# Delta layer of a four-layer network: chunk matrices fetched during the input phase, one block for inversion and recurrence, shifted values copied earlier

**Profiler page.** How to read it: one execution, slowest core, us unless ns; L and a number is a source line. 1 busy time by engine, 2 the same in 40 slices (tenths; PEclk the granted TensorE clock), 3 DMA queues, 4 the chain that set the end, 5 groups by cost and what they waited for, 6 DMA issues and landing times. The chain is left out here.

```text
span 5741.3 us, 109449 instructions
## 1 busy us (share of the span) xinstructions
PE 4466.9 (78%) x39865; PEld 2819.1 (49%) x39865; DVE 3847.6 (67%) x9051; ACT 2404.3 (42%) x4553; POOL 1819.3 (32%) x2360
## 2 busy tenths in 40 slices
PE   4699999688850965676956589999565999788998
PEld 3122222366520964444844344544344777566776
DVE  6688888676967434886778567776685555585553
ACT  3488887411520124441022256666322444223443
POOL 2455553111446001332144344443343110262110
PEclk9699999988975568666978689999777999888999
DMA  1222221000342443000000123321000000000001
GB/s 43 52 52 50 47 49 37 6 2 9 133 133 55 131 111 84 33 28 11 1 0 0 30 53 58 59 55 38 1 0 20 1 0 0 1 1 1 0 0 30
DMA packets 211004, 202.78 MB, mean 35 GB/s; under 512 B 26115, under 2 KB 188543, under 8 KB 209967
## 3 DMA queue, kind: packets, MB, share of 16 engines
q1 hardware_dynamic: 210607, 197.46, 14.6%
HBM read 119.15 MB, written 72.88 MB: 33 GB/s over the span
## 5 line engine op out<-in xcount | busy, mean ns | idle before, releaser
L534 DVE TENSOR_REDUCE rotary_maxima<-rotary_ps_s 128x1 f32<-128x512 f32 x1024 | 643.8, 682 | 119.0 <-PE rotary_ps_s L697 117.1
L534 DVE TENSOR_REDUCE alibi_maxima<-alibi_ps_s 128x1 f32<-128x128 f32 (+3 forms) x1024 | 451.3, 484 | 232.2 <-PE alibi_ps_s L705 225.6
L782 ACT ACTIVATE rotary_probs<-rotary_ps_s 128x512 f32<-128x512 f32 x1024 | 552.5, 597 | 128.2 <-PE rotary_ps_s L721 125.8
L2200 DVE SCALAR_TENSOR_TENSOR x<-moe_ps_out,moe_weights,x 128x128 f32 (+1 forms) x1024 | 285.6, 344 | 457.8 <-PE moe_ps_out L2241 430.2
L2241 PEld LDWEIGHTS moe_ps_out<-w_moe_w,moe_hidden 128*128 128x128 f32 x4096 | 495.0, 192 | 108.2 <-issue 80.4
L2241 PE MATMUL moe_ps_out<-w_moe_w,moe_hidden 128*128 128x128 f32 x4096 | 500.6, 275 | 0.0
L2290 ACT ACTIVATE moe_hidden<-moe_ps_hidden,w_moe_b 128x512 f32<-128x512 f32 x512 | 345.5, 687 | 360.1 <-PE moe_ps_hidden L2228 348.0
L2228 PE MATMUL moe_ps_hidden<-moe_z,w_moe_w 128*128 128x512 f32 x1024 | 488.3, 599 | 0.0
L782 ACT ACTIVATE alibi_probs<-alibi_ps_s 128x512 f32<-128x512 f32 (+3 forms) x1024 | 394.7, 441 | 213.5 <-PE alibi_ps_s L729 210.3
L217 POOL TENSOR_TENSOR moe_rstd<-moe_meanvar,eps 128x4 f32<-128x4 f32 x64 | 12.7, 199 | 907.4 <-DVE moe_meanvar L190 907.4
L697 PE MATMUL rotary_ps_s<-rotary_k_stack,rotary_q_stack 64*128 64x512 bf16 x1024 | 251.0, 404 | 51.2 <-DMA rotary_k_stack<-rotary_parts 26.6
(11 more groups left out here) (489 smaller groups left out, 10369.5 us busy)
## 6 DMA issues: line engine op xcount, KB each, us to landing
rotary_parts<-rotary_part SPq DMA_DIRECT2D x96, 128.0 KB, 2.1
rotary_q_stack<-rotary_parts SPq DMA_DIRECT2D x192, 64.0 KB
rotary_k_stack<-rotary_parts SPq DMA_DIRECT2D x192, 64.0 KB
convolve_bands<-in_filters SPq DMA_DIRECT2D x192, 64.0 KB, 2.6
alibi_parts<-alibi_part SPq DMA_DIRECT2D x96, 128.0 KB, 2.3
alibi_q_stack<-alibi_parts SPq DMA_DIRECT2D x192, 64.0 KB
alibi_k_stack<-alibi_parts SPq DMA_DIRECT2D x192, 64.0 KB
delta_kq<-convolved SPq DMA_DIRECT2D x16, 512.0 KB, 3.4
```

The source lines that it names most:

```text
L534: v.tensor_reduce(maxima[:, blk, 2 * pair + two:2 * pair + two + 1], ps_s1[(j - 1 + u) % 3][:, 0:keys_of(blk)], AXIS.X, ALU.max).then_inc( ...
L782: nc.scalar.activation(probs[u % 8][:, 0:T - lo], ps_s2[(j - 2 + u) % 3][:, 0:T - lo], ACT.Exp).then_inc(s.exp_made, 1)
L2200: v.scalar_tensor_tensor(xb, ps_out[e % 2][:, b:b + 1, :], weights[par][:, b, e:e + 1], xb, ALU.mult, ALU.add).then_inc(s.added, 1)
```

**Old kernel.**

- times of three runs: 5741.13, 5736.31, 5753.84 us (median 5741.13)
- the profiled execution, its own time: 5743.12 us
- its span, first to last instruction: 5741.3 us
- mean granted TensorE clock: 0.853 of full speed
- PE busy: 4466.9 us (78%)
- DVE busy: 3847.6 us (67%)
- ACT busy: 2404.3 us (42%)
- POOL busy: 1819.3 us (32%)
- delta layer, first three phases and convolutions: about 1400 to 2229 us of the span

**Reference program.**

```python
A = jnp.where(tril_strict, kb @ jnp.swapaxes(k, -1, -2), 0.0)     # one 32x32 matrix per chunk and head
inv = solve_triangular(eye + A, eye, lower=True)
u = inv @ v
w = inv @ kb
def step(S, xs):                                                  # over the 16 chunks of a sequence
    q_i, k_i, u_i, w_i = xs
    attn = jnp.where(tril, q_i @ jnp.swapaxes(k_i, -1, -2), 0.0)
    u_adj = u_i - w_i @ S
    o_i = q_i @ S + attn @ u_adj
    S = S + jnp.swapaxes(k_i, -1, -2) @ u_adj
    return (S, o_i)
short, long_, wide = fir(v, fir_s), fir(v, fir_l), fir(v, fir_wd) # causal filters of 3, 31 and 64 taps
```

**Change tried.**

- `units`, a tensor of 32 KB a partition, lives through the first four phases. During the input phase SP fetches `a` of each finished sequence into it, two transfers a sequence, one round behind the stores; the stores are written without a loop for that.
- `delta_inverse` is gone as a phase. Its work stands at the head of the recurrence's block. The zeroing of `inv` is divided between DVE and POOL, and the ones are written by two fills of DVE.
- kq, vb and ku of the first quarter are loaded while the inversion runs. `inverseT` is stored in two halves of four transfers; the first half holds the chunks of quarters 0 and 1, whose inverses are loaded back after it lands. The second ring buffer of kq, ku and vb lies in the space of `inv`, so the rest of quarter 1 is loaded after the second half has landed.
- State, `o_hc` and `o_cm` become single; the transposition of a quarter waits for the output store of the quarter before it.
- `early` lies in `units` and is filled during the recurrence, after the loads of quarter 1 and ahead of those of quarter 2.

```diff
@@ l1_attn
-        with nc.sbuf_tensor("v_reversed", [P, seqs * BLK, C], F32) as k.vrev:
+        with nc.sbuf_tensor("v_reversed", [P, seqs * BLK, C], F32) as k.vrev, nc.sbuf_tensor("units", [P, seqs * BLK * C], F32) as k.units:
             delta_inputs(k, spare)
-            delta_inverse(k, spare)
             delta_recurrence(k, spare)
@@ delta_inputs, SP
+            def load_units(i, par):
+                sp.wait_ge(stored[par], 16 * 6 * (i // 2 + 1))
+                for half in range(2):
+                    far = d["a"][i, :, half * T // 2:(half + 1) * T // 2].rearrange("(h i) t -> h i t", h=GH)
+                    sp.dma_start(units[i * 2 * GH + half:(i + 1) * 2 * GH:2].rearrange("p (i t) -> p i t", i=CHUNK), far).then_inc(s.units_loaded, 16)
...
-            pipelined(sp, k.seqs, [(3, store)])
-            for par in range(2):
-                sp.wait_ge(stored[par], 48 * k.seqs)
+            unrolled(k.seqs, [(3, lambda i: store(i, i % 2)), (4, lambda i: load_units(i, i % 2))])
+            sp.wait_ge(s.units_loaded, 16 * 2 * k.seqs)
@@ delta_recurrence, buffers
+    a = k.units[:].rearrange("p (i n j) -> p i n j", i=CHUNK, n=HALF)
+    inv_flat = ph.sb("inv", [U, CHUNK * HALF * CHUNK])
...
+    tmp_flat = ph.sb("tmp", [U, HALF * CHUNK * CHUNK // 4])
...
+    early = k.units[:].rearrange("p (n c) -> p n c", c=C)
...
+    kq = [[ph.sb(f"kq{c}", [P, 2, G, Q, 2 * CHUNK]), part(inv_flat, 2 * c * W, 2, G, Q, 2 * CHUNK)] for c in range(CHAINS)]
...
+    o_hc = [part(tmp_flat, c * W, 2, G, Q, DH) for c in range(CHAINS)]
+    o_cm = [ph.sb(f"o_cm{c}", [P, 2, G, Q * DH]) for c in range(CHAINS)]
+    state = [ph.sb(f"state{c}", [P, 2, G, DH]) for c in range(CHAINS)]
@@ delta_recurrence, SP
-            for q in range(RING):
-                for c in range(CHAINS):
-                    load(0, c, q)
+            for c in range(CHAINS):
+                load_inputs(0, c, 0)
+            sp.wait_ge(si.updates, LAST)
+            sp.wait_ge(si.pool_updates, LAST)
+            units_out(sp, 0, si.first_stored)
+            sp.wait_ge(si.first_stored, 16 * GH)
+            for c in range(CHAINS):
+                load_inverse(0, c, 0)
+            units_out(sp, 1, si.rest_stored)
+            for c in range(CHAINS):
+                load_inverse(0, c, 1)
+            sp.wait_ge(si.rest_stored, 16 * GH)
+            for c in range(CHAINS):
+                load_inputs(0, c, 1)
+            sp.wait_ge(si.early_zeroed, 1)
+            sp.dma_start(early[0:HALF_BLOCK], k.vrev[HALF_BLOCK:]).then_inc(si.early_here, 16)
+            for q in range(seqs):
+                sp.dma_start(early[HALF_BLOCK:, q * BLK + 1:(q + 1) * BLK], k.vrev[0:HALF_BLOCK, q * BLK:(q + 1) * BLK - 1]).then_inc(si.early_here, 16)
@@ delta_recurrence, POOL and DVE ahead of the 31 steps
+            g.memset(inv_flat[:, CHUNK * HALF * CHUNK // 2:], 0.0).then_inc(si.zeroed, 1)
...
+            v.memset(inv_flat[:, 0:CHUNK * HALF * CHUNK // 2], 0.0).then_inc(si.zeroed, 1)
+            dve.wait_ge(si.zeroed, 2)
+            v.memset(diagonal, 1.0).then_inc(si.ones, 1)
+            v.memset(inv[:, LAST, :, LAST], 1.0).then_inc(si.ones, 1)
@@ delta_recurrence, DVE
-                at_least(dve, stored[c][q % RING], 16 * GH * (n // RING))
-                v.transpose(o_cm[c][q % RING][:].rearrange("p e b t -> p (e b t)"),
-                            o_hc[c][q % 2][:].rearrange("p e b n v -> p (e b n v)")).then_inc(o_turned[c], 1)
+                if n:
+                    dve.wait_ge(stored[c][(q - 1) % RING], 16 * GH * ((n - 1) // RING + 1))
+                v.transpose(o_cm[c][:].rearrange("p e b t -> p (e b t)"),
+                            o_hc[c][:].rearrange("p e b n v -> p (e b n v)")).then_inc(o_turned[c], 1)
@@ long_convolutions, SP
-            sp.dma_start(early[0:HALF_BLOCK], k.vrev[HALF_BLOCK:]).then_inc(s.early_here, 16)
-            for q in range(seqs):
-                sp.dma_start(early[HALF_BLOCK:, q * BLK + 1:(q + 1) * BLK], k.vrev[0:HALF_BLOCK, q * BLK:(q + 1) * BLK - 1]).then_inc(s.early_here, 16)
```

More of the change, by code:

```diff
@@ L1119, in delta_inputs @@
     ss = ph.sb("ss", [P, 2, CHUNKS])
+    units = k.units
     out = {n: [ph.sb(f"{n}{j}", [P, T]) for j in range(2)] for n in ("vb", "a", "n")}
@@ L1309, in _ @@
             sp.dma_start(taps_kv[:], k.io["d_taps_kv"]).then_inc(s.taps_here, 16)
-            pipelined(sp, k.seqs, [(3, store)])
-            for par in range(2):
-                sp.wait_ge(stored[par], 48 * k.seqs)
-    ph.close()
-def delta_inverse(k, spare):
-    nc, d, seqs = k.nc, k.d, k.seqs
-    ph = Phase(nc, "delta_inverse", spare)
-    s = ph.signals("loaded zeroed ones products updates pool_products pool_updates stored")
-    U = seqs * GH * 2
-    HALF = CHUNKS // 2
-    POOLED = 2
-    LAST = CHUNK - 1
[L1327 to L1341, removed]
-    def product_of(c, chunks, t):
-        rows, below, n = c + 1, LAST - c, chunks.stop - chunks.start
-        return t[:, 0:rows * n * below].rearrange("p (j n i) -> p j n i", j=rows, n=n)
-    def multiply(e, c, chunks, t):
-        rows, below, n = c + 1, LAST - c, chunks.stop - chunks.start
-        return e.tensor_tensor(product_of(c, chunks, t), inv[:, 0:rows, chunks, c].unsqueeze(3).broadcast_to([U, rows, n, below]),
-                               a[:, c, chunks, c + 1:].unsqueeze(1).broadcast_to([U, rows, n, below]), ALU.mult)
-    def subtract(e, c, chunks, t):
-        left = inv[:, 0:c + 1, chunks, c + 1:]
-        return e.tensor_tensor(left, left, product_of(c, chunks, t), ALU.subtract)
[L1359 to L1385, removed]
-            dve.wait_ge(s.loaded, 16 * 2 * GH)
-            for c in range(LAST):
-                at_least(dve, s.updates, c)
-                multiply(nc.vector, c, own, tmp[0]).then_inc(s.products, 1)
-                dve.wait_ge(s.products, c + 1)
-                subtract(nc.vector, c, own, tmp[0]).then_inc(s.updates, 1)
@@ L1432, in delta_recurrence, with units_out, product_of, multiply @@
     flat = lambda t: t.rearrange("p b n e -> p b (n e)")
+    def units_out(eng, half, sem):
+        for h in range(GH):
+            far = d["inverseT"][:, h * CHUNK:(h + 1) * CHUNK, half * T // 2:(half + 1) * T // 2]
+            eng.dma_start(far, inv[h * 2 + half::2 * GH].rearrange("p i n j -> p i (n j)")).then_inc(sem, 16)
+    def product_of(c, chunks, t):
+        rows, below, n = c + 1, LAST - c, chunks.stop - chunks.start
+        return t[:, 0:rows * n * below].rearrange("p (j n i) -> p j n i", j=rows, n=n)
+    def multiply(e, c, chunks, t):
+        rows, below, n = c + 1, LAST - c, chunks.stop - chunks.start
+        return e.tensor_tensor(product_of(c, chunks, t), inv[:, 0:rows, chunks, c].unsqueeze(3).broadcast_to([U, rows, n, below]),
+                               a[:, c, chunks, c + 1:].unsqueeze(1).broadcast_to([U, rows, n, below]), ALU.mult)
+    def subtract(e, c, chunks, t):
+        left = inv[:, 0:c + 1, chunks, c + 1:]
+        return e.tensor_tensor(left, left, product_of(c, chunks, t), ALU.subtract)
     with nc.Block() as block:
@@ L1507, in _ @@
                 third(g, 1, CHUNKS - 1)
+        @block.gpsimd
+        def _(pool):
+            g = nc.gpsimd
+            g.memset(inv_flat[:, CHUNK * HALF * CHUNK // 2:], 0.0).then_inc(si.zeroed, 1)
+            pool.wait_ge(si.ones, 2)
+            for c in range(LAST):
+                at_least(pool, si.pool_updates, c)
+                multiply(g, c, pooled, tmp[1]).then_inc(si.pool_products, 1)
+                pool.wait_ge(si.pool_products, c + 1)
+                subtract(g, c, pooled, tmp[1]).then_inc(si.pool_updates, 1)
+            pool.wait_ge(si.updates, LAST)
+            pool.wait_ge(si.pool_updates, LAST)
+            g.memset(early[HALF_BLOCK:].rearrange("p (s b) c -> p s b c", b=BLK)[:, :, 0, :], 0.0).then_inc(si.early_zeroed, 1)
         @block.vector
```

69 lines of the change are left out of this document (45 added, 24 removed).

**Estimate beforehand.** Transfers were taken to bound three nearly idle stretches (24.4, 34.9, 24.0 us), PE the recurrence. -7.1 - 22.6 + 11.3 - 19.1 = -37.5 us from 5743.1 gives 5705.6, and 5703 us against the median; range 5686 to 5722.

**After the run.** Change in run time: -0.73%.

| | before | after |
|---|---|---|
| median | 5743.05 us (4 runs, 5736.31 to 5753.84) | 5701.71 us (4 runs, 5696.03 to 5708.41) |
| profiled execution, its span | 5743.12, 5741.3 us | 5708.41, 5706.6 us |
| mean granted TensorE clock | 0.853 | 0.857 |

The change saves 41.3 us; the ratio is 0.9927, 95% interval [0.9912, 0.9942]. The forecast was 5703 us, and -37.5 on the profiled execution.

What follows compares the result with a forecast made beforehand.

Steps and rivals of the forecast that it cites:

- Seam 1: Inputs to inversion: small loads issued beside the input phase and a divided fill bring the first multiply earlier, -7.1 us.
- The price: Time of one 128 KB load between inputs and inversion, taken as 2.8 us, with ends of 0.7 and 5.1.
- the rule: A transfer uses the largest engine count up to 16 dividing both sides' slowest dimension: small loads get 4, sum -37.5 us.
- (b): Inputs to inversion: small loads spread like large ones, 0.7 us each, 8.4 us less, 5695 us; chance 0.14.
- (d): Input phase: small loads so slow that it waits for its own stores, 59 us lost, 5762 us; chance 0.05.
- Seam 2: Inversion to recurrence: four stores and four inverse loads precede chain 0; its second step comes at 22.2 us, -22.6 us.
- Inside the recurrence: Quarter 2's loads queue behind the 17 `early` copies and single output buffers make transposes wait: +11.3 us, once.
- the forecast waits of 4 to 12 us at the ninth step: Expected profile sign in the recurrence: waits on a load and on an output store there, and none later.
- rival (c): Recurrence: the transfer jam does not drain, quarter 3 loses another 11 to 16 us, 5717 us; chance 0.13.
- rival (a): Recurrence: the early copies stall nothing, as transfers at its start go faster than in line, 5692 us; chance 0.16.
- Seam 3: Recurrence to convolutions: the 17 copies and their fill are gone, so the first band is issued at phase start, -19.1 us.
- the signs of being wrong: No wait at the ninth step, four last loads landing within 4 us, later quarters waiting, or the input phase growing.

Runs made afterwards that it cites:

- early_back: Changed kernel with the 17 copies for `early` moved back to the head of the convolutions; 5703.88 us, ratio 0.9925.
- spread: Changed kernel with the chunk-matrix loads split to one partition each, 256 loads of 32 KB instead of 32; measured once, 5696.51 us.

**Why the prediction was right, and where its steps were not.**

**Seam 1, -7.1 forecast, -9.1 measured.** Three terms were off. A load in the open took 131 KB / 54 GB/s = 2.43 us and not 2.8; DVE's first fill came 0.9 us after SP's first issue and not 1.8 (1705.19, 1706.11); and the phase change took 4.0 us and not 3.0, for the last packets of the loads began before 1701.2 and SP issued next at 1705.19 (columns as in the earlier trace rows):

```profile
1701.20:1705.10 3.90, 0.00 (x0) 0.00 (x0) 0.00 (x0) 0.00 (x0) 0.00 (x0) 0.50 0.00 0
```

Both halves of the fill did run side by side (3.52 on POOL, 3.47 on DVE), as taken. The price was right to 0.4 us, but the reasons given for it were not shown, and that it came out so near is in part luck. The Trainium skill (DMA: Bandwidth & Descriptors, "Why a DMA increments its semaphore by 16 and not by 1") fits the trace in the count: the share of 0.27 is about four engines, 0.14 about two. But the price did not follow the count, on which the prediction let it hang (-37.5 with the rule, -46 without): two engines moved 48 GB/s and four 54. The prediction's own reason, a quarter of the partitions to go into, did not hold as a price of each partition either, by the same run. Rivals (b) and (d) fell: a load never came near 0.7 us, and steady rounds of the input phase took 14.93 to 14.97 us with and without the loads (the 16.1 of the prediction is the last round's).

**Seam 2, -22.6 forecast, -22.7 measured.** Chain 0 began 15.7 us after the first store (forecast 15.5), its second step came at 22.0 (22.2). The run with whole stores adds what the sum could not show: of the 9 us that the split saves here, about 7 buy nothing while the copies make the ninth step late.

**Inside the recurrence, +11.3 forecast, +12.2 measured.** Chain 1's load let its ninth step begin 86.6 us after the first store; 82.6 was forecast. The order of transfers was right. What the prediction did not have is the issue wait: 8.2 us in two waits, at worst 4.76, while the 32 KB pieces ran. They ate the slack ahead of the load, so the forecast waits of 4 to 12 us at the ninth step showed as 2.6 and 3.1. With the pieces cut, the waits came out as written (6.5 on the load, 6.05 and 7.18 on the stores), and the time stayed. No later quarter waited on a load or a store, so rival (c) fell; rival (a) fell since there was a stall. The +12.2 is not all at one place: by chain 1's transposes 2.7 us lie in the first quarter, with 2.1 of issue waits, 10.9 in the second, and 1.4 came back later.

**Seam 3, -19.1 forecast, -17.8 measured.** SP entered the next phase 8.65 us after the last transpose instead of 7.33, 1.3 later, and issued its band at once.

**Not forecast.** The stage ahead of the last stores took 3.9 us more, and a growth of the input phase was one of the signs of being wrong. The first store of the phase was 2.2 late already, before any new load was issued; from there to the last store it was 1.7. The six profiled executions with this code took 287.1 to 290.1 us against 286.2 in the one profile of before, and from first to last store 232.2 to 234.3 against 232.1, so a small cost of the new loads, within the spread between executions, isn't ruled out. The convolutions took 3.9 us less. They did so in nearly all runs, early_back among them, where the copies stand at their head again (113.8 us), so the copies aren't the cause. In spread, with the same code as the changed kernel there, they took 117.1, so this too can be spread between executions; what makes it stays open. The two cancel, with single terms up to 3.9 us off: that the sum came out at -37.4 for -37.5 is luck, and what holds is the four terms, each within 2 us.

**What to carry to other kernels.**

A transfer that is moved from an idle stretch into a busy one is not free there: ask which loads stand behind it in its queue and when they are due, and put it behind the last that is urgent. Ask the same of the stores that then stand behind it. Copy in short pieces where an engine with many instructions runs beside it, or its instructions wait. And when a wait disappears from the trace while the time stays, look for a second one beneath it before you count the first as the cause.

**What the runs showed of the hardware.**

PE's instructions come over DMA, in packets of about 16 KB. Beside a copy in 32 KB pieces none came for 12.5 us and PE stood still for 7.5 us; with pieces of 2 KB no wait of this kind beside the copies was over 1 us. Loads of 1 KB pieces into four partitions moved 54 GB/s with about four of the 16 engines busy, and into two partitions 48 GB/s with about two: neither count sets the price alone. A load of 32 KB took SP 0.59 us to issue, and they followed each other by 0.63 us, which bounds such loads at 52 GB/s.
